# A new order of calls on all engines, with the first nine periods written out, in a software-pipelined decoder block

**Trace summary.** One profiled execution on the slowest core, in us unless ns is written; L12 is line 12 of the kernel. 1 busy time (PEld: TensorE's weight loads), 2 busy tenths in 40 slices (PEclk: granted clock), 3 DMA queues, 4 the chain that ended last, 5 costly groups with the idle time before them and its releaser, 6 DMA issues.

```text
span 791.7 us, 31542 instructions
## 1 busy us (share of the span) xinstructions
PE 755.8 (95%) x11796; PEld 610.1 (77%) x11796; DVE 541.6 (68%) x1398; ACT 535.6 (68%) x1943; POOL 526.1 (66%) x857
## 2 busy tenths in 40 slices
PE   7999999999999999999999999999999999788995
PEld 5778888888888888888888888888888887666563
DVE  3467777777777777777777777777777778445663
ACT  2367777777777777777777777777777776664452
POOL 4466677666777677777767766677676776454454
PEclk8999999999999999999999999999999999999997
DMA  6000111001111000000000000000000000343340
GB/s 235 9 9 9 29 37 36 21 29 36 37 36 37 15 14 24 23 23 17 23 24 23 23 15 15 17 15 17 17 13 13 10 10 2 88 161 110 100 116 20
DMA packets 24563, 29.86 MB, mean 38 GB/s; under 512 B 3416, under 2 KB 20700, under 8 KB 24416
## 3 DMA queue, kind: packets, MB, share of 16 engines
q1 hardware_dynamic: 20912, 19.66, 8.2%
q0 software_dynamic: 2784, 6.56, 2.4%
q10 hardware_dynamic: 720, 1.63, 0.6%
HBM read 16.82 MB, written 11.47 MB: 36 GB/s over the span
## 4 chain that ended last, share of the span: by engine, by line
PE 91%; ACT 2%; issue 2%; DVE 2%; another core or an unknown queue 1%; DMA 1%; POOL 1%; POOLq 0%; SPq 0%; ACTq 0%; DVEq 0%
PE P L315 10%; PE P L280 8%; PE P L290 8%; PE P L356 7%; PE P L300 7%; PE P L342 5%; PE P L328 5%; PE P L232 4%; PE P L215 4%; PE P L247 4%; PE P L374 4%; PE P L421 4%; PE P L382 2%; PE P L255 2%; PE P L345 1%
## 5 line engine op out<-in xcount | busy, mean ns | idle before, releaser
L884 ACT ACTIVATE PX<-P,mx 128x128 f32<-128x128 f32 x512 | 182.4, 384 | 25.6 <-DVE mx L596 25.6
L596 DVE TENSOR_REDUCE mx<-P 128x4 f32<-128x512 f32 x128 | 81.2, 679 | 112.9 <-PE P L315 112.9
L1054 POOL TENSOR_TENSOR PX<-PX,mx 128x512 f32<-128x512 f32 x128 | 130.5, 1041 | 40.4 <-DVE mx L601 40.4
L884 ACT ACTIVATION_READ_ACCUMULATOR PX<-P,mx 128x1 f32 x512 | 114.6, 224 | 0.0
L893 ACT ACTIVATE PT<-P 128x512 f32<-128x512 f32 x128 | 69.9, 598 | 65.6 <-PE P L328 65.6
L848 ACT ACTIVATE PS<-P 128x512 f32<-128x512 f32 x128 | 66.1, 602 | 53.5 <-PE P L236 53.5
L1000 POOL TENSOR_SCALAR st<-st 128x1 f32<-128x1 f32 x96 | 22.1, 230 | 120.5 <-DVE st L504 116.8
L1049 POOL TENSOR_TENSOR rq<-rq,tq 128x1024 f32<-128x1024 f32 x32 | 75.6, 2364 | 24.8 <-DVE rq L560 24.8
L315 PE MATMUL P<-rk,rq 32*128 32x128 f32 x2048 | 85.1, 283 | 6.0 <-issue 5.7
L535 DVE TENSOR_REDUCE nmf<-P 128x4 f32<-128x512 f32 x128 | 79.5, 683 | 13.0 <-PE P L215 13.0
L315 PEld LDWEIGHTS P<-rk,rq 32*128 32x128 f32 x2048 | 71.4, 186 | 15.5 <-issue 14.8
(11 more groups left out here) (155 smaller groups left out, 1836.7 us busy)
## 6 DMA issues: line engine op xcount, KB each, us to landing
xrow<-z_xs SPq DMA_DIRECT2D x39, 136.0 KB
ew<-in_ew SPq DMA_DIRECT2D x9, 384.0 KB, 3.3
z_xs<-c SPq DMA_DIRECT2D x8, 408.0 KB
x<-in_x SPq DMA_DIRECT2D x32, 64.0 KB, 1.7
cxT<-in_ctxT SPq DMA_DIRECT2D x31, 64.0 KB, 1.7
z_xs<-c SPq DMA_DIRECT2D x8, 136.0 KB, 1.9
out<-yst,xrow POOLq DMA_INDIRECT x39
wk<-in_wk SPq DMA_DIRECT2D x1, 512.0 KB, 4.1
```

The source lines that it names most:

```text
L596: dve.tensor_reduce(mx[b % 3][:, 0, r, :], v3(bank(f"ds{r}")), AX.X, ALU.max, negate=True).then_inc(S["v_dm"][r], 1)
L884: t = act.activation(PX[(4 * b + r) % 6][:, c, :], p[:, c * 128:c * 128 + 128], ACT.Exp, bias=m[:, 0, r, c:c + 1], scale=1.0, accum_out=m[ ...
L1054: pool.tensor_tensor(X[:, :, :], X[:, :, :], mx[b % 3][:, 2, r, :].rearrange("p (h a) -> p h a", a=1).to_broadcast([128, 4, 128]), ALU.mul ...
```

**Starting point.**

| | before |
|---|---|
| median of 3 timed runs | 797.93 us (796.94 to 798.8) |
| the profiled execution | 793.82 us, span 791.7 us, mean granted clock 0.988 |
| PE busy | 755.8 us (95% of the span), 11,796 matmuls |
| DVE, ACT, POOL busy | 541.6, 535.6, 526.1 us (68%, 68%, 66%) |
| PE in the chain that ended last | 91% |
| HBM | 16.82 MB read, 11.47 MB written, 36 GB/s over the span |

**Computes.**

```python
x = x + _L0_attn_ref(_layernorm(x), w_in, b_in, w_out, b_out)
x = x + _L0_xattn_ref(_layernorm(x), ctx_1024, ctx_1024, wq, wk, wv, wo)
x = x + _L0_ffn_ref(_layernorm(x), up, gate, down, router, w_up_s, w_gate_s, w_down_s)
# in the last:
idx = jnp.argmax(x_ @ router.T, axis=-1)              # one expert per row
ye = jnp.einsum('ebh,ech->ebc', silu(g) * u, down)    # that expert's output is kept
ys = silu(x_ @ w_gate_s.T) * (x_ @ w_up_s.T) @ w_down_s.T
```

**Modification.** All engines get a new order of calls inside a period, many with another offset of the batch; `BANK` and `WARM` are new (194 filler matmuls instead of 182), and there are 45 periods instead of 46. Ahead of the loop, the calls that fall into the first nine periods are written out one by one through `first`, which notes in `begun` how far a stage has come, so that the loop leaves these calls out. More tile stages run inside the loop. On the sync engine, rows 1 and 2 of x and context 1 are issued ahead of the value and query weights. The stages themselves are the same.

```diff
-LOOP = dict(xt=11, xg=10, xr=8, xy=8, xl=21)
+LOOP = dict(xt=13, xg=12, xr=10, xy=9, xl=21)
...
-BANK = dict(a=0, cnt=1, dn=6, ds0=1, ds1=0, ds2=3, ds3=4, dt0=2, dt1=5, dt2=0, dt3=5, et=4, gu=4, hi0=7, hi1=3, kE=5,
-            kO=7, ln=2, lo0=6, lo1=1, nmt=5, oT=0, po=7, pos=5, qE=1, qO=3, qkv=2, rt=6, s0=4, s1=3, s2=0, s3=1,
...
-WARM = {('a', 0): 36, ('a', 1): 14, ('nmt', 0): 43, ('kE', 1): 13, ('cnt', 0): 13, ('qO', 0): 9, ('ds0', 0): 22,
-        ('cnt', 1): 19, ('nmt', 2): 13}
-S0, PERIODS = 28, 46
+BANK = dict(a=4, cnt=4, dn=0, ds0=5, ds1=0, ds2=7, ds3=2, dt0=4, dt1=5, dt2=1, dt3=3, et=0, gu=0, hi0=7, hi1=0, kE=5,
+            kO=6, ln=7, lo0=2, lo1=1, nmt=4, oT=1, po=3, pos=3, qE=7, qO=2, qkv=1, rt=2, s0=7, s1=4, s2=5, s3=1,
...
+WARM = {('a', 0): 36, ('s0', 0): 25, ('kE', 1): 14, ('st0', 0): 9, ('po', 0): 33, ('cnt', 0): 13, ('x1', 0): 8, ('qO',
+        0): 8, ('ds0', 0): 21, ('x1', 1): 13, ('a', 3): 14}
+S0, PERIODS = 28, 45
...
+        begun = {}
+
+        def first(f, b, *more):
+            begun[(f,) + more] = b + 1
+            f(b, *more)
+
         def batch(f, b, *more):
-            if 0 <= b < NB:
+            if begun.get((f,) + more, 0) <= b < NB:
                 f(b, *more)
...
+            first(a_tr, 0)
+            first(r_k, 0, 0)
+            first(a_qkv, 0)
+            first(r_k, 0, 1)
+            first(b_s, 0)
+            first(r_k, 1, 0)
+            first(a_tr, 1)
+            first(c_v, 0, 1)
+            first(a_qkv, 1)
...
             for s in range(PERIODS):
                 batch(c_v, s - 4, 1)
-                tile(x_tr, "xt", s - 36, 0)
-                tile(x_up, "xg", s - 37, 3)
-                tile(x_hT, "xr", s - 37, 1)
-                tile(x_dn, "xy", s - 37, 0)
+                tile(x_hT, "xr", s - 37, 2)
+                batch(b_x1, s - 5)
+                tile(x_up, "xg", s - 36, 0)
+                batch(b_s, s - 4)
+                tile(x_dn, "xy", s - 37, 2)
+                batch(e_tr, s - 7)
...
             load_x(0)
+            load_x(1)
             sp.dma_start(wk[:, :, :, :].rearrange("p e c n -> p (e c n)"), A["wk"]).then_inc(S["d_wk"], 16)
-            load_x(1)
+            load_cx(1)
+            load_x(2)
             sp.dma_start(wvT[:, :, :].rearrange("p t n -> p (t n)"), A["wvT"]).then_inc(S["d_wv"], 16)
-            load_cx(1)
             sp.dma_start(wq[:, :, :, :].rearrange("p e c n -> p (e c n)"), A["wq"]).then_inc(S["d_wq"], 16)
-            load_x(2)
             load_cx(2)
```

More of the change, by code:

```diff
@@ L439, in x_dn @@
                           stop=True).then_inc(S["t_xy"], 1)
+            first(a_tr, 0)
[7 more added lines that the diff above has]
+            first(a_qkv, 1)
+            first(b_nm, 0)
+            first(b_st, 0)
+            first(b_pv, 0)
+            first(c_v, 0, 0)
+            first(b_oT, 0)
+            first(b_cn, 0)
+            first(b_x1, 0)
@@ new lines, in _ @@
+            first(b_s, 1)
+            first(r_k, 1, 1)
+            first(c_v, 1, 1)
+            first(b_ln, 0)
+            first(r_q, 0, 1)
+            first(a_tr, 2)
+            first(r_q, 0, 0)
+            first(b_nm, 1)
+            first(a_qkv, 2)
+            first(b_st, 1)
+            first(d_s, 0)
+            first(b_pv, 1)
+            first(c_v, 1, 0)
+            first(c_v, 2, 1)
+            first(b_oT, 1)
+            first(r_k, 2, 0)
+            first(b_cn, 1)
+            first(b_x1, 1)
@@ new lines, in _ @@
+            first(b_s, 2)
+            first(a_tr, 3)
+            first(r_k, 2, 1)
+            first(b_ln, 1)
+            first(d_t, 0, 1)
+            first(d_t, 0, 0)
+            first(r_q, 1, 0)
+            first(b_nm, 2)
+            first(r_q, 1, 1)
+            first(b_st, 2)
+            first(d_pv, 0, 1)
+            first(d_pv, 0, 0)
+            first(c_v, 2, 0)
+            first(a_qkv, 3)
+            first(d_s, 1)
+            first(b_pv, 2)
+            first(d_wo, 0)
+            first(b_oT, 2)
@@ new lines, in _ @@
+            first(r_k, 3, 0)
+            first(b_cn, 2)
+            first(c_v, 3, 1)
+            first(b_x1, 2)
+            first(b_s, 3)
+            first(e_tr, 0)
+            first(r_k, 3, 1)
+            first(a_tr, 4)
+            first(f_up, 0)
+            first(b_ln, 2)
+            first(d_t, 1, 0)
+            first(d_t, 1, 1)
+            first(r_q, 2, 0)
+            first(b_nm, 3)
+            first(r_q, 2, 1)
+            first(d_pv, 1, 1)
+            first(b_st, 3)
+            first(d_pv, 1, 0)
@@ new lines, in _ @@
+            first(a_qkv, 4)
+            first(c_v, 3, 0)
+            first(d_s, 2)
+            first(b_pv, 3)
+            first(d_wo, 1)
+            first(f_pos, 0)
+            first(b_oT, 3)
+            first(r_k, 4, 0)
+            first(f_dn, 0)
+            first(b_cn, 3)
+            first(c_v, 4, 1)
+            first(b_x1, 3)
+            first(b_s, 4)
+            first(e_tr, 1)
+            first(r_k, 4, 1)
+            first(a_tr, 5)
+            first(f_up, 1)
+            first(b_ln, 3)
@@ new lines, in _ @@
+            first(d_t, 2, 0)
+            first(d_t, 2, 1)
+            first(r_q, 3, 0)
+            first(r_q, 3, 1)
+            first(b_nm, 4)
+            first(d_pv, 2, 1)
+            first(b_st, 4)
+            first(d_pv, 2, 0)
+            first(a_qkv, 5)
+            first(c_v, 4, 0)
+            first(d_s, 3)
+            first(b_pv, 4)
+            first(d_wo, 2)
+            first(b_oT, 4)
+            first(f_pos, 1)
+            first(r_k, 5, 0)
+            first(f_dn, 1)
+            first(b_cn, 4)
@@ L441, in _ @@
             for s in range(PERIODS):
                 batch(c_v, s - 4, 1)
-                tile(x_tr, "xt", s - 36, 0)
-                tile(x_up, "xg", s - 37, 3)
-                tile(x_hT, "xr", s - 37, 1)
-                tile(x_dn, "xy", s - 37, 0)
-                batch(b_ln, s - 5)
-                batch(d_pv, s - 6, 0)
[L449 to L461, removed]
-                batch(d_s, s - 5)
+                tile(x_hT, "xr", s - 37, 2)
+                batch(b_x1, s - 5)
+                tile(x_up, "xg", s - 36, 0)
+                batch(b_s, s - 4)
@@ new lines, in _ @@
+                tile(x_dn, "xy", s - 37, 2)
+                batch(e_tr, s - 7)
+                tile(x_hT, "xr", s - 37, 3)
+                tile(x_tr, "xt", s - 36, 2)
+                batch(r_k, s - 4, 1)
+                batch(a_tr, s - 3)
+                tile(x_up, "xg", s - 36, 1)
+                batch(f_up, s - 7)
+                batch(b_ln, s - 5)
+                batch(d_t, s - 6, 0)
+                batch(d_t, s - 6, 1)
+                batch(r_q, s - 5, 1)
+                batch(b_nm, s - 4)
@@ new lines, in _ @@
+                batch(r_q, s - 5, 0)
+                tile(x_dn, "xy", s - 37, 3)
+                batch(d_pv, s - 6, 1)
+                batch(b_st, s - 4)
+                batch(d_pv, s - 6, 0)
+                batch(a_qkv, s - 3)
+                tile(x_hT, "xr", s - 36, 0)
+                tile(x_tr, "xt", s - 36, 3)
+                batch(c_v, s - 4, 0)
+                tile(x_up, "xg", s - 36, 2)
+                batch(d_s, s - 5)
+                tile(x_tr, "xt", s - 35, 0)
+                batch(b_pv, s - 4)
@@ L463, in _ @@
+                batch(d_wo, s - 6)
+                tile(x_dn, "xy", s - 36, 0)
+                tile(x_hT, "xr", s - 36, 1)
+                tile(x_up, "xg", s - 36, 3)
+                batch(f_pos, s - 7)
+                batch(b_oT, s - 4)
                 batch(r_k, s - 3, 0)
[L464 to L467, removed]
                 batch(f_dn, s - 7)
-                batch(a_qkv, s - 3)
@@ L470, in _ @@
-                batch(b_oT, s - 4)
-                batch(d_wo, s - 6)
+                tile(x_dn, "xy", s - 36, 1)
                 batch(b_cn, s - 4)
[L473 to L481, removed]
@@ L482, in _ @@
-                batch(b_s, s - 3)
-                tile(x_hT, "xr", s - 36, 0)
+                tile(x_tr, "xt", s - 35, 1)
             for j in range(LOOP["xy"], NT + 3):
@@ L749, in x_y @@
                                   ALU.add).then_inc(S["v_xy"], 1)
-            for s in range(PERIODS):
-                tile(x_gate, "xg", s - 37, 1)
-                batch(r_k3, s - 4)
-                tile(x_gate, "xg", s - 37, 2)
+            first(a_stats, 0)
+            first(a_stats, 1)
+            first(r_k1, 0)
+            first(a_v, 0)
+            first(a_km, 0)
+            first(r_k3, 0)
+            first(b_max, 0, 2)
+            first(b_max, 0, 0)
+            first(b_max, 0, 1)
@@ new lines, in _ @@
+            first(b_max, 0, 3)
+            first(a_stats, 2)
+            first(r_k1, 1)
+            first(a_km, 1)
+            first(a_stats, 3)
+            first(a_v, 1)
+            first(b_cn, 0)
+            first(a_stats, 4)
+            first(b_x1, 0)
+            first(b_max, 1, 3)
+            first(b_max, 1, 0)
+            first(b_max, 1, 2)
+            first(b_max, 1, 1)
```

(362 more changed lines are left out.)

6 lines of the change are left out of this document (3 added, 3 removed).

**Forecast.** The prediction took TensorE to bound the kernel and expected nothing from the steady stretch; 2 us at the start plus 3 us at the end made 5 us off 797.9, or 793 us, with a range of 786 to 801 us.

**Effect.** The kernel now needs 2.6% less time.

| | before | after |
|---|---|---|
| median | 797.43 us (796.87 to 798.8) | 776.57 us (775.51 to 777.47) |
| ratio after / before | | 0.9735, 95% interval 0.9717 to 0.9754 |
| span of the profiled execution | 791.7 us | 773.4 us |
| PE busy | 755.8 us | 734.6 us |
| PE matmuls | 11,796 | 11,808 (12 more fillers) |

The kernel is 2.65% faster, 20.9 us. The windows of the kernel after answer to the earlier trace rows; columns are the window, its length, busy time of PE, PEld, DVE, ACT and POOL with the instructions in brackets, PEclk, DMA share and GB/s.

What follows compares the result with a forecast made beforehand.

Steps and rivals of the forecast that it cites:

- steady stretch: From 80 to 640 us: TensorE idles only 6.1 us, so nothing was expected, give or take 2 us.
- The start gives 2 us: First 60 us: some 21 us of TensorE idle time and fillers; x rows 1 and 2 coming earlier win 2 us.
- The end gives 3 us: From 660 to 740 us: TensorE idles 8.9 us; more expert tile steps in the loop fill waits, winning 3 us.
- The way to the other side: In 32 periods TensorE waits 0.3 us more for freed banks, about 10 us, giving 803 us; slower by over 0.2%: 0.25.

**Why the time fell by 2.65%, and why the prediction was wrong.**

**The main cause** is one that neither the printed part of the diff nor the title names: where GpSimd issues the indirect scatter of finished rows (`f_send`) against the matmuls of TensorE. In the old order it came right after the addition of the rotated queries, and so its 1.11 us of issue began 0.1 us before the 64 short score matmuls of the cross-attention (`d_s`). TensorE faltered in the middle of them and then stopped for about 0.5 us, until the issue was over, in every steady period: d_s took 2.93 us, and 1.95 to 2.00 us in the early batches without a scatter. The new order puts the scatter ahead of the two additions, where it falls on long matmuls, and d_s takes 1.94 us. Moving this one line in the old kernel, with all else untouched, gave 774.8 us against 795.1 us for the kernel before on the same chip; the whole change gave 776.6 against 797.4. Adding a useless indirect scatter in the old place brought the old time back, 801.3 us, where a plain DMA in that place gave 779.0 us. The placing is not all of it: with the scatter put back on `d_s` in the kernel after, the time rose only to 784.5 us, and `d_s` took 2.23 us; in the new order of TensorE two long matmuls run just ahead of it. Either change alone thus removes most of the stop, and their gains do not add; that it is the long matmuls that help is argued and not shown.

**"TensorE is busy 553.94 of 560 us, so a new order can win at most 6.1 us there" (steady stretch: 0, give or take 2 us).** This is the step that failed. The steady stretch won 28.4 us in 26 periods of the profiled runs. Of the 1.15 us by which the usual period fell (21.18 to 20.03), moving the scatter alone gives 0.88 us (21.18 to 20.30), and the other 0.27 us is left to the new order of TensorE and the rest. Summed over the 26 periods that line alone gave 17.7 us; it left some periods longer than usual, for a reason that stays open. The idle time was the wrong measure: the stop was counted as busy for the most part, because a matmul's row lasts some 0.28 us while the next one can start 0.03 us later, and the ends are modelled. The Trainium skill, "Perfetto Trace Analysis", section "Per-instruction lifecycle: what the profiler-reported window actually captures", says that the profile's end of a TensorE instruction is an estimate from its size. The trace agrees: from the first to the fourteenth matmul of `d_s` it took 1.17 us in one steady period, where 13 steps of 0.03 us make 0.4 us, and only 0.2 us of that shows as idle time. The clue stood in the waits of the kernel before, in 60 to 640 us, whose one line for TensorE was this:

```profile
PE P L315 <- issue: 5.7, 26, 0.2
```

Only 5.7 us, but 26 times, once in every steady period and always at the same line. Its cost was to be read from starts: 2.93 against 2.0 us for the same 64 matmuls in an early batch, or a period of 21.2 us against 20.2 us before the first scatter.

**"The start gives 2 us."** It gave 2.7 us up to the first batch of the router stage, and then one period of 27.5 us, against 20.2 us before, took 7.3 us back. This was not foreseen. In the new order the sync engine issues the next context ahead of the next row of x; that context waits for TensorE's value matmuls, so the row was issued only at 82.64 us, VectorE waited 6.8 us for it, and TensorE 4.0 us behind VectorE. TensorE's granted clock was then 0.50 over 86 to 91 us, the lower of its two levels (1.2 GHz against the full 2.4 GHz), and `d_s` took 3.68 us instead of 1.94. The Trainium skill, "TensorE: Matmul & The Clock Gate", Part 1, says the clock has just those two levels and falls when the engine is not busy; the trace agrees, with a wait of 4.0 us ahead of the stretch at 0.50. With only the two loads swapped, the row ahead of the context, the kernel after took 768.4 us and this period 20.6 us.

**"The end gives 3 us", by more expert tiles inside the loop.** Wrong in sign in the last four batches, where 6.2 us were lost; 0.7 us came back behind them. TensorE's idle time did not shrink: 3.4 us in 640 to 660, 2.0 us in 660 to 680 and 4.5 us in 680 to 700 us. The loss belongs to the new order: with the scatter moved in the old order the last four periods took 76.5 us, as in the kernel before (76.6), and 82.8 us in the kernel after. The longest single waits of TensorE there are 3.5 us for ScalarE's copy of the softmax weights and 1.4 us for the rows of the loop's first expert tile from DRAM. No run took the end apart, so the split stays open.

**The way to the other side, 0.3 us more per period for freed banks**, did not happen: the period became shorter, and TensorE idles 0.9 us in the 540 us from 100 to 640, against 6.1 us before.

**The range, 786 to 801 us,** missed the time by 9.4 us. The direction was right by luck: it was to come from the two ends, which together lost 10 us, and the gain came from the steady stretch, which was put at nothing.

**What to carry to other kernels.**

Where one engine is busy almost all the time, compare its work per period (the count of instructions, or the start-to-start time of one group in different periods) rather than its idle time; a short wait without a named releaser that occurs once per period is worth a look, however small its sum. Look then at what every other engine begins at that moment: an indirect DMA on GpSimd belongs over long matmuls. In a queue with strict order, put the load that has no wait of its own ahead of the one that waits for a slow engine, and look above all at the first periods, where the lead is short.

**What the runs showed of the hardware.**

- While GpSimd issues an indirect DMA (1.11 us), a run of short matmuls that start 0.03 us apart stops after some 20 to 30 of them (the bias matmuls ahead of `d_s` counted in), and goes on 0.15 to 0.20 us after the issue ends. ScalarE, which waited for TensorE's result from just before, also starts 0.2 us after it. Long matmuls under the same issue do not notice (1.04 us with and without it for eight), and VectorE and ScalarE start five instructions each under it where it falls on the output projection, so it is not a halt of all engines.
- The cost goes with what went before: 0.98 us per period behind 48 short matmuls, 0.29 us behind two long ones that took 1.02 us, in two orders of TensorE that differ in more than this. That fits a store of issued work that a dense stretch has already drained, and that the issue keeps from being refilled. This is argued, not shown. The Trainium skill, "DMA: Bandwidth & Descriptors", section "SWDGE vs HWDGE vs iDMA", says that software on GpSimd computes the descriptors and writes them to rings in on-chip memory; no run here shows whether that writing is what gets in TensorE's way.
- A plain DMA issued by GpSimd kept it for 0.68 us, an indirect one of the same tile for 1.11 us.
